# LSTM gate products on one column half with one tanh for two gates; MoE up-projection over 64 weight rows in two row halves

**Trace summary.** How to read it: one execution, slowest core, us unless ns; L and a number is a source line. 1 busy time by engine, 2 the same in 40 slices (tenths; PEclk the granted TensorE clock), 3 DMA queues, 4 the chain that set the end, 5 groups by cost and what they waited for, 6 DMA issues and landing times.

```text
span 835.6 us, 13963 instructions
## 1 busy us (share of the span) xinstructions
PE 732.8 (88%) x5224; PEld 395.5 (47%) x5224; DVE 341.1 (41%) x1247; ACT 288.9 (35%) x1390; POOL 126.3 (15%) x146
## 2 busy tenths in 40 slices
PE   6898999999999999998998988888888888888886
PEld 3565555556556655544333743343333333343333
DVE  4434444444444434335536053333333333333333
ACT  2322222222222222223540014444444444444443
POOL 3333333333333333600000000000000000000000
PEclk8557666665665556576999989989999999989998
DMA  7000000000000000000000000000000000000000
GB/s 260 1 1 2 2 0 0 0 0 0 0 0 0 0 0 0 0 1 0 0 1 1 0 2 1 2 1 2 1 2 1 2 1 2 1 2 1 2 1 14
DMA packets 2578, 6.30 MB, mean 8 GB/s; under 512 B 1372, under 2 KB 1953, under 8 KB 2337
## 3 DMA queue, kind: packets, MB, share of 16 engines
q1 hardware_dynamic: 2530, 5.68, 2.0%
HBM read 5.42 MB, written 0.26 MB: 7 GB/s over the span
## 4 chain that ended last, share of the span: by engine, by line
PE 60%; DVE 19%; ACT 15%; issue 5%; POOL 1%; DVEq 0%; POOLq 0%
PE bk L311 15%; PE bk L638 10%; DVE bk L1077 6%; ACT gp L803 5%; DVE mem L1080 5%; ACT bk L804 5%; ACT bk L808 4%; PE bk L524 4%; PE bk L423 4%; PE bk L595 3%; DVE a0y L907 3%; PE bk L433 2%; PE bk L654 2%; PE bk L542 2%; PE bk L375 1%
## 5 line engine op out<-in xcount | busy, mean ns | idle before, releaser
L654 PE MATMUL bk<-idle 128*64 128x512 bf16 x720 | 205.6, 392 | 0.0
L638 PEld LDWEIGHTS bk<-mem,lvh 65*64 65x64 f32 x1536 | 83.3, 139 | 181.3 <-DVE mem L1080 181.0
L638 PE MATMUL bk<-mem,lvh 65*64 65x4 f32 x1536 | 105.9, 208 | 59.0 <-DVE mem L1080 58.9
L311 PE MATMUL bk<-idle 128*128 128x256 bf16 x608 | 145.2, 392 | 2.1 <-POOL lrcur L258 2.1
L1077 DVE TENSOR_TENSOR_SCAN bk<-bk,gp 64x12 f32<-64x12 f32 x256 | 46.6, 182 | 148.2 <-ACT bk L804 148.2
L803 ACT ACTIVATE gp<-bk 64x8 f32<-64x8 f32 x256 | 43.8, 171 | 153.4 <-PE bk L638 153.4
L311 PEld LDWEIGHTS bk<-idle 128*128 128x128 bf16 x608 | 66.8, 128 | 42.0 <-issue 11.5
L654 PEld LDWEIGHTS bk<-idle 128*64 128x64 bf16 x720 | 62.2, 114 | 23.9 <-issue 3.0
L274 POOL TENSOR_TENSOR mem<-mem,gcur 128x1024 f32<-128x1024 f32 x16 | 30.3, 1893 | 209.4 <-DVE mem L934 209.2
L1080 DVE SCALAR_TENSOR_TENSOR mem<-og,bk 64x4 f32<-64x4 f32 x256 | 38.6, 151 | 53.7 <-ACT bk L808 53.7
L806 ACT ACTIVATE og<-bk 64x4 f32<-64x4 f32 x256 | 42.8, 167 | 6.1
(11 more groups left out here) (273 smaller groups left out, 847.3 us busy)
## 6 DMA issues: line engine op xcount, KB each, us to landing
cw<-in_cw SPq DMA_DIRECT2D x1, 3456.0 KB, 11.0
w<-in_w SPq DMA_DIRECT2D x1, 520.0 KB
w<-in_w SPq DMA_DIRECT2D x1, 512.0 KB
xs<-in_x SPq DMA_DIRECT2D x1, 256.0 KB, 2.6
out<-xs SPq DMA_DIRECT2D x1, 256.0 KB, 2.1
memw<-in_memw SPq DMA_DIRECT2D x1, 128.0 KB, 2.1
wqkv<-in_wqkv SPq DMA_DIRECT2D x1, 96.0 KB, 2.4
c1p<-in_c1p SPq DMA_DIRECT2D x1, 66.0 KB
```

Source lines behind the costliest of these rows:

```text
L311: nc.tensor.matmul(bk[:, bank, 0:256], idle[:, 0:128], idle[:, 128:128 + 256], start=True, stop=True)
L638: return nc.tensor.matmul(bk[row:row + D, 2 * (s // CH % 2) + k, c:c + B], lvh[:, g, :], hist[:, s, :], start=False, stop=True, skip_group ...
L654: nc.tensor.matmul(bk[0:D, 5, 0:FILL_N], idle[:, 0:D], idle[:, 128:128 + FILL_N], start=True, stop=True)
```

**Old kernel.**

| what | value |
|---|---|
| time, median of 3 runs | 831.36 us (821.57 to 834.31) |
| the profiled execution's own time | 837.43 us |
| its span | 835.6 us |
| TensorE busy | 732.8 us (88%) |
| VectorE, ScalarE, GpSimd busy | 341.1, 288.9, 126.3 us |
| granted TensorE clock, 380 to 400, 400 to 440, 500 to 700 us | 0.66, 1.00, 0.97 |
| TensorE busy, 400 to 420 and 420 to 440 us (MoE) | 20.00 and 20.00 us |
| ScalarE gelu, VectorE weighting, busy in 380 to 450 us | 19.1, 19.5 us |
| ScalarE copy of the bias row into w1g (L753) | 1.86 us |
| longest wait of VectorE (L831) for ScalarE's root, 380 to 412 us | 3.6 us |
| chain of waits, 600 to 604 us: products, tanh g, tanh i, scan, h, tanh c, issue | 23.2, 17.1, 15.6, 14.5, 12.2, 11.4, 11.4% |

**Reference program.**

```python
# layer 2: mixture of experts, E = 8, H = 256, D = 64, top 2
xn = layer_norm(t)
xe = xn[None] * ln_g[:, None] + ln_b[:, None]
h  = gelu(einsum('end,edh->enh', xe, W1) + b1[:, None])
y  = einsum('enh,ehd->end', h, W2) + b2[:, None]
out = sum over the top 2 experts of weight * y
# layer 4: LSTM over 256 steps, batch 4, hidden 64
def step(carry, xs):
    h, c = carry
    i_t = sigmoid(xi_t + h @ V_i)
    g_t = tanh(xg_t + h @ V_c)
    o_t = sigmoid(xo_t + h @ V_o)
    c_new = h * c + i_t * g_t
    h_new = o_t * tanh(c_new)
    return (h_new, c_new), h_new
```

**Patch.** In the LSTM, all three gate products go to output rows 0 to 63, into three banks next to each other, over 64 weight rows; the scale of 0.5 for i and o moves into the weights. One tanh reads the banks of g and i and writes both into one SBUF tile; the scan runs over 16 columns, (state + d0) * d1, instead of 12. A fourth fill matmul of 256 columns follows the three. In the MoE, the weights of a group's two products lie on rows 0 to 63 and 64 to 127, x is copied to both halves of x2A, and the bias, with the layer norm's shift folded in, is added by gelu. The first gelus move ahead of the router's tanh.

```diff
+FILL_LAST = 256
...
-        lng = sb("lng", [D, E])
-        lnb = sb("lnb", [D + 1, E])
-        w1 = sb("w1", [D + 1, E, H])
-        w1g = sb("w1g", [128, E, H])
+        lng = sb("lng", [128, E])
+        lnb = sb("lnb", [128, E])
+        w1 = sb("w1", [128, E, 128])
+        w1g = sb("w1g", [128, E, 128])
+        b1 = sb("b1", [128, HC, E])
+        b1e = sb("b1e", [128, HC, E])
...
-        lu = sb("lu", [D + 1, 3, D])
-        lv = sb("lv", [D, 3, D])
+        lu = sb("lu", [D + 1, 3, 2 * D])
+        lv = sb("lv", [128, 3, D])
...
-        xcT = x2A[0:D + 1]
+        xcT = sb("xcT", [D + 1, NTOK])
...
-        hist = part(S * B, S + 1, B)[0:D + 1]
-        lvh = sb("lvh", [D + 1, 3, D])
-        gp = sb("gp", [D, B, 3])
-        og = sb("og", [D, B])
-        cs = bk[0:D, 4, 0:6 * B].rearrange("p (n b k) -> p n b k", n=2, b=B)
+        hist = part(S * B, S + 1, B)
+        lvh = sb("lvh", [128, 3, D])
+        gx = sb("gx", [128, 2, B, 4])
+        og = sb("og", [128, B])
+        cs = bk[0:D, 6, 0:8 * B].rearrange("p (n b k) -> p n b k", n=2, b=B)
+        tanh_c = bk[0:D, 6, 8 * B:9 * B]
...
-            nc.gpsimd.memset(gp[:, :, :], 0.0)
+            nc.gpsimd.memset(gx[:, :, :, 0], 0.0)
+            nc.gpsimd.memset(gx[:, :, :, 1], 1.0)
+            nc.gpsimd.memset(gx[:, 0, :, 3], 1.0)
+            nc.gpsimd.memset(gx[:, 1, :, 3], 0.0).then_inc(sem("gx_init"), 1)
...
-            nc.gpsimd.memset(w1g[:, :, :], 0.0)
-            nc.gpsimd.memset(x2A[:, :], 0.0).then_inc(sem("zeros"), 1)
-            pool.wait_ge(sem("zeros"), 1)
-
-            pool.wait_ge(sem("ld_w1"), 48)
-            nc.gpsimd.tensor_tensor(w1g[0:D, :, :], w1[0:D, :, :], wide(lng[:, :], H), ALU.mult).then_inc(sem("w1g"), 1)
+            nc.gpsimd.memset(xcT[:, :], 1.0).then_inc(sem("ones"), 1)
+
+            pool.wait_ge(sem("ld_w1"), 64)
+            nc.gpsimd.tensor_tensor(w1g[:, :, :], w1[:, :, :], wide(lng[:, :], 128), ALU.mult).then_inc(sem("w1g"), 1)
...
+            for c in range(HC):
+                nc.tensor.matmul(bk[:, 4 + c, 0:E], ident[:, :], b1[:, c, :], start=True, stop=False, skip_group_check=True)
             for e in range(E):
-                ins = nc.tensor.matmul(bk[64:65, 4 + e // 2, (e % 2) * H:(e % 2 + 1) * H], lnb[:, e:e + 1], w1[:, e, :],
-                                       start=True, stop=True)
-            ins.then_inc(sem("w1row_ps"), 1)
+                for c in range(HC):
+                    r = slice(c * D, (c + 1) * D)
+                    ins = nc.tensor.matmul(bk[:, 4 + c, e:e + 1], w1[r, e, :], lnb[r, e:e + 1], start=False, stop=True,
+                                           skip_group_check=True)
+            ins.then_inc(sem("b1e_ps"), 1)
...
+                if g % E == 0:
+                    pe.wait_ge(sem("x2A"), 2 * (g // E + 1))
                 for c in range(HC):
                     k = g * HC + c
-                    if k >= 4:
+                    r = slice(c * D, (c + 1) * D)
+                    if g >= 2:
                         pe.wait_ge(sem("hT"), k - 3)
-                    nc.tensor.matmul(bk[:, 4 + k % 4, :], w1g[:, g % E, c * 128:(c + 1) * 128],
-                                     x2A[:, g // E * 512:(g // E + 1) * 512], start=True, stop=True).then_inc(sem("hid_ps"), 1)
+                    nc.tensor.matmul(bk[:, 4 + k % 4, :], w1g[r, g % E, :], x2A[r, g // E * 512:(g // E + 1) * 512],
+                                     start=True, stop=True).then_inc(sem("hid_ps"), 1)
...
-            pe.wait_ge(sem("w1row"), 1)
-            for g in range(3):
+            pe.wait_ge(sem("w1g"), 1)
+            pe.wait_ge(sem("b1e"), 1)
+            for g in range(2):
                 up_proj(g)
             pe.wait_ge(sem("W8"), 1)
             for n in range(NT):
                 ins = nc.tensor.transpose(bk[0:E, n // 4, (n % 4) * 128:(n % 4 + 1) * 128], W8[:, n, :], ident[:, :])
             ins.then_inc(sem("W8T_ps"), 1)
-            for g in range(3, LEAD):
+            for g in range(2, LEAD):
...
+            pe.wait_ge(sem("lstm_w"), 1)
+            HALF = (slice(0, D), slice(D, 2 * D))
 
             def inputs_part(chunk, g):
 
-                k, row = gate_at[g]
-                nc.tensor.matmul(bk[row:row + D, 2 * (chunk % 2) + k, 0:CH * B], lu[:, g, :], t3T[:, chunk * CH:(chunk + 1) * CH, :],
+                nc.tensor.matmul(bk[:, 3 * (chunk % 2) + g, 0:CH * B], lu[:, g, :], t3T[:, chunk * CH:(chunk + 1) * CH, :],
                                  start=True, stop=False, skip_group_check=True)
 
-            def recurrent(s, g):
-
-                k, row = gate_at[g]
+            def recurrent(s, g, k, n):
+
                 c = s % CH * B
-                return nc.tensor.matmul(bk[row:row + D, 2 * (s // CH % 2) + k, c:c + B], lvh[:, g, :], hist[:, s, :],
+                return nc.tensor.matmul(bk[HALF[n], 3 * (s // CH % 2) + g, c:c + B], lvh[HALF[k], g, :], hist[HALF[k], s, :],
                                         start=False, stop=True, skip_group_check=True)
 
             for g in range(3):
...
             pe.wait_ge(sem("h_zeros"), 1)
             for s in range(S):
                 pe.wait_ge(sem("h_new"), s + 1)
-                recurrent(s, 0)
-                recurrent(s, 1).then_inc(sem("gates_ig"), 1)
-                recurrent(s, 2).then_inc(sem("gate_o"), 1)
+                recurrent(s, 0, 0, 0).then_inc(sem("gates_ig"), 1)
+                recurrent(s, 1, 0, 0).then_inc(sem("gates_ig"), 1)
+                recurrent(s, 2, 0, 0).then_inc(sem("gate_o"), 1)
                 fills = FILL
                 if 2 <= s % CH < 5 and s // CH + 1 < S // CH:
                     inputs_part(s // CH + 1, s % CH - 2)
                     fills = max(fills - 1, 0)
-                for _ in range(fills if s + 1 < S else 0):
-                    nc.tensor.matmul(bk[0:D, 5, 0:FILL_N], idle[:, 0:D], idle[:, 128:128 + FILL_N], start=True, stop=True)
+                if s + 1 < S:
+                    for n in [FILL_N] * fills + [FILL_LAST]:
+                        nc.tensor.matmul(bk[0:D, 7, 0:n], idle[:, 0:D], idle[:, 128:128 + n], start=True, stop=True)
...
-                    act.wait_ge(sem("w1row_ps"), 1)
-                    act.wait_ge(sem("w1g"), 1)
-                    nc.scalar.copy(w1g[D:D + 1, :, :].rearrange("p (k n) h -> p k (n h)", k=4), bk[64:65, 4:8, :]).then_inc(sem("w1row"), 1)
+                    act.wait_ge(sem("b1e_ps"), 1)
+                    nc.scalar.copy(b1e[:, :, :], bk[:, 4:6, 0:E]).then_inc(sem("b1e"), 1)
...
-                nc.scalar.copy(x2A[0:D, n * 512:(n + 1) * 512], bk[0:D, 2 + n, :]).then_inc(sem("x2A"), 1)
+                for c in range(2):
+                    nc.scalar.copy(x2A[c * D:(c + 1) * D, n * 512:(n + 1) * 512], bk[0:D, 2 + n, :]).then_inc(sem("x2A"), 1)
 
             def gelus(g):
                 if g >= E:
                     act.wait_ge(sem("down"), g - E + 1)
                 for c in range(HC):
                     act.wait_ge(sem("hid_ps"), g * HC + c + 1)
-                    nc.scalar.activation(hT[:, g % E, c, :], bk[:, 4 + (g * HC + c) % 4, :], ACT.Gelu).then_inc(sem("hT"), 1)
-
+                    nc.scalar.activation(hT[:, g % E, c, :], bk[:, 4 + (g * HC + c) % 4, :], ACT.Gelu,
+                                         bias=b1e[:, c, g % E:g % E + 1]).then_inc(sem("hT"), 1)
+
+            act.wait_ge(sem("b1e"), 1)
+            gelus(0)
             act.wait_ge(sem("md"), 1)
             nc.scalar.activation(p1[:, :], md[:, :], ACT.Tanh, scale=0.5).then_inc(sem("p12"), 1)
-            for g in range(3):
-                gelus(g)
+            gelus(1)
...
-            act.wait_ge(sem("rec_init"), 1)
+            act.wait_ge(sem("gx_init"), 1)
             for s in range(S):
                 cols = slice(s % CH * B, (s % CH + 1) * B)
-                bank = 2 * (s // CH % 2)
-                act.wait_ge(sem("gates_ig"), s + 1)
-                nc.scalar.activation(gp[:, :, 0:2], wide(bk[0:D, bank, cols], 2), ACT.Tanh)
-                nc.scalar.activation(bk[0:D, 6, 1:3 * B:3], bk[D:2 * D, bank, cols], ACT.Tanh, scale=0.5).then_inc(sem("in_gate"), 1)
+                bank = 3 * (s // CH % 2)
+                act.wait_ge(sem("gates_ig"), 2 * s + 2)
+                nc.scalar.activation(gx[0:D, :, :, 2], bk[0:D, bank:bank + 2, cols], ACT.Tanh).then_inc(sem("in_gate"), 1)
                 act.wait_ge(sem("gate_o"), s + 1)
-                nc.scalar.activation(og[:, :], bk[0:D, bank + 1, cols], ACT.Tanh, scale=0.5)
+                nc.scalar.activation(og[0:D, :], bk[0:D, bank + 2, cols], ACT.Tanh)
                 act.wait_ge(sem("c_new"), s + 1)
-                nc.scalar.activation(bk[0:D, 6, 16:16 + B], cs[:, s % 2, :, 2], ACT.Tanh, scale=0.5).then_inc(sem("tanh_c"), 1)
+                nc.scalar.activation(tanh_c, cs[:, s % 2, :, 3], ACT.Tanh, scale=0.5).then_inc(sem("tanh_c"), 1)
...
-            nc.vector.memset(lvh[D:D + 1, :, :], 0.0)
```

(76 more changed lines are left out.)

**Effect.** New time over old: 1.035, so slower.

The changed kernel takes 864.45 us (median of 10 runs, 849.41 to 888.77) against 831.75 us before (10 runs, 821.57 to 839.22). The ratio is 1.035, 95% interval 1.024 to 1.045: slower by 3.5%, where 784 us was forecast. The profiled execution took 874.15 us, its span is 872.3 us. Ratios and intervals in this document compare the faster runs of each kernel, and medians are over all its runs, which is why these two medians alone would give 1.039.

What follows compares the result with a forecast made beforehand. The prediction took a chain of waits to bound the LSTM and TensorE the MoE. From 831 us it subtracted 33 (LSTM), 13 (up-projection) and 2 (bias row), giving 783; it predicted 784 us, range 766 to 806.

Steps and rivals of the forecast that it cites:

- MoE 13 us less by passes side by side: MoE up-projection: if row halves overlap as column halves do, a pass falls from 0.50 to about 0.3 us, 13 us less.
- 2 us for the bias row: MoE: the 1.86 us copy of the bias row goes, with part of VectorE's 3.6 us wait, saving 2 us.
- One tanh saves 0.17 us: LSTM step: without the second gate tanh the scan starts about 0.19 us after the first, not 0.36, saving 0.17 us.
- 0.03 us for g and i in sequence: LSTM step: g and i share one half of TensorE's columns, estimated to cost 0.03 us more for the pair.
- A gap should be left behind the longer fill, TensorE not the limit: LSTM step: the longer fill adds an estimated 0.11 us of streaming, still leaving TensorE a gap; waits set the step.
- 0.13 less: LSTM step: net saving of 0.13 us a step after what is given back, 33 us in all.
- The sum: Whole kernel: 831 less 33 (LSTM), 13 (up-projection) and 2 (bias row) gives 783 us.
- The way to end slower: LSTM: on one column half passes wait for each other, 0.20 us each; step grows 0.33 us, about 900 us; slower: 0.03.
- the LSTM part, forecast at 33 us: LSTM: 256 steps, each a net 0.13 us shorter, save 33 us in all.

**Why the prediction was wrong.**

**Main cause.** The change puts LSTM products over 64 weight rows between fill matmuls over 128 rows. Each crossing leaves a gap on TensorE, twice a step. With the products over 65 rows (one zero row more) and all else as changed, the kernel took 820.97 instead of 864.45 us; so the crossings cost 43.5 us, more than the 32.7 us by which the change lost. The forecast of 784 us missed by 80 us: these 43.5, and 37 that even the kernel with 65 rows stands above it. The gaps at 2.4 GHz: products start 0.12 us after h, not 0.06, and fills 0.44 us after the products, not 0.37. At 1.2 GHz a step takes 2.36 us with them and 2.08 without, whether products go to 65 rows or fills to 64.

The Trainium skill (TensorEngine Tiling (Array Packing), Key Properties) says that changing the tiling mode, and not just the tile, drains TensorE; its section Available Configurations lists row tilings of 64 and of 128 rows. The traces agree: 64 rows next to 128 leave a gap, 65 next to 128 do not, and 64 next to 64 do not (seen at 1.2 GHz only).

**How the gaps became 43 us.** Profiled executions with and without them differ by 52.7 us in the LSTM (384.1 and 331.4). At full clock there were 211 steps, of which 176 plain ones lost 0.066 us each and 35 right behind a product for later inputs 0.14 each, about 17 us. The 39 steps at 1.2 GHz lost 10 us (31 times 0.28 and 8 times 0.19). The other 25 us or so are that 39 steps ran at 1.2 GHz and not 10. The traced execution of the changed kernel, 874.15 us, is 10 us above its median, so this last part is probably smaller in the median run; no trace of that run was taken.

The clock fell near the LSTM's start in every kernel and in most of them again later. In the changed kernel it stood at 1.2 GHz for 37, 10 and 51 us (from 481, 655 and 788 us on), with 65 rows for 24 and 3 us. What sets how long it stays low is open. The length of the half-clock step alone does not: with all products on one column half and no crossings a step took 1.867 us and 41 ran at 1.2 GHz, with 65 rows it took 2.080 us and 10 did.

**Step by step:**

- *MoE 13 us less by passes side by side, 2 us for the bias row.* The mechanism was right, the size too large. The up-projection's passes went from 32.1 to 19.8 us busy, but the MoE from its first up-projection pass to its last down-projection pass only from 55.9 to 47.4 us, 8.5 less. TensorE did not stay the limit: it now waits 2.5 us for the router's weights from VectorE, where it waited 0.0 before. The MoE part alone gave 818.95 against 830.31 us, 11.4 less (ratio 0.976 to 0.998); the 2 us for the bias row cannot be told apart in that. The Trainium skill (TensorE: Matmul & The Clock Gate, Part 3) says that matmuls in different row groups run at the same time; the trace agrees, since 64 passes of 512 columns that took 0.50 us each now take 0.31.
- *One tanh saves 0.17 us.* The number was nearly right, partly by luck. The scan starts 0.21 us after the first tanh instead of 0.36, 0.15 less. But in the kernel before with all products on one column half, two tanh still in it, that distance was 0.26 us; so 0.10 of the 0.15 came with the move to one half, which the forecast did not see, and 0.05 from the merged tanh.
- *0.03 us for g and i in sequence.* Mis-sized: 0.10 us, the first tanh starting 0.43 instead of 0.33 us after the products. The spacing of 40 ns that it was worked out from was an average over six passes, four of which lay on two column halves and started nearly in pairs. Single records of the trace show 0.058 us between passes on one half and 0.007 between first passes on different halves. With this and the tanh, a step without crossings takes 1.246 us, 0.046 less than before, where 0.13 less was forecast.
- *A gap should be left behind the longer fill, TensorE not the limit.* This is the step that failed: the forecast put the cost of going between 64-row products and 128-row fills at nothing. The fill itself was harmless: added alone to the kernel before it gave 829.28 us, a ratio of 0.998. With it and products over 65 rows the products start 0.06 us after h, as before. Only with crossings is TensorE full: products and their gap 0.44 us, fills and theirs 0.87 us, 1.31 us in all.
- *The sum took full clock for granted.* The trace of before had 9 steps at 1.2 GHz, of 1.65 us each, and the sum did not ask what such a step would become. It became 2.36 us, 39 times.
- *The way to end slower, each pass waiting for the end of the one before (900 us).* The kernel did end slower, but not by this mechanism: passes on one half start 0.058 us apart, not 0.20.

Even without crossings the LSTM part, forecast at 33 us, gains nothing that shows: 820.97 us, and 818.95 with the MoE part alone. In the traces the LSTM with 65 rows takes 331.4 us, 1.4 less than before. At full clock it saves 0.046 us in each of 202 plain steps, 9 us. About 1 us goes again in the 40 steps at full clock right behind an input product, 1.32 instead of 1.29 us (that product now spans 128 columns where the fills span 64, which was not tried apart), and about 6 us at 1.2 GHz, where a plain step takes 2.08 instead of 1.65 us.

**What to carry to other kernels.**

Before products and fills are interleaved, compare the rows and columns that each spans: 64 next to 128 rows cost 0.066 us per step of two crossings at 2.4 GHz and 0.28 at 1.2, and one zero row more cost nothing here. A loop whose fills keep the clock up has two lengths, one at each clock; work out both, and ask at each whether TensorE or the chain of waits is the limit. When passes of the limiting engine get shorter, look for the next wait behind them: here the router's weights took back 2.5 of 12.3 us. Average spacing of small matmuls hides which of them run side by side; read the single starts before moving them to one half.

**What the runs showed of the hardware that was not expected.**

- Fills over 64 rows did not hold the clock. Same columns, same count, TensorE busy 500 of 500 us, and 1.2 GHz in all 255 steps; with 128-row fills and products over 65 rows, at the same step of 2.080 us, only 10 steps of the LSTM ran there.
- One fill of 256 columns fewer per step, with the crossings in, kept the traced LSTM at 1.2 GHz for all of its 556 us. The kernel took 1040.85 us.
- In the kernel before, the tanh that reads PSUM rows 64 to 127 starts 0.18 to 0.19 us after one that reads rows 0 to 63; reading rows 0 to 63 as well, 0.07 us. The tanh of o behind it came down from 0.17 to 0.06 us as well. The Trainium skill (ScalarE: Activation LUTs, What ACT_TABLE_LOAD costs) says that back-to-back ACTIVATEs overlap by about 93 ns. The trace agrees on one row half, 0.17 - 0.07 = 0.10 us of overlap, and shows none across halves.
